# A recommender's attention layers: score blocks of 16 history columns whole, one block at a time, in place of units of 8 in a pipeline

**Profiler page.** How to read it: one execution, slowest core, us unless ns; L and a number is a source line. 1 busy time by engine, 2 the same in 40 slices (tenths; PEclk the granted TensorE clock), 3 DMA queues, 4 the chain that set the end, 5 groups by cost and what they waited for, 6 DMA issues and landing times.

```text
span 606.5 us, 7699 instructions
## 1 busy us (share of the span) xinstructions
PE 471.1 (78%) x1642; PEld 245.9 (41%) x1643; DVE 372.1 (61%) x1033; ACT 181.9 (30%) x429; POOL 438.6 (72%) x460
## 2 busy tenths in 40 slices
PE   0058979959878689695989689795998779886993
PEld 0024445425444345442545245442554335433552
DVE  7665674555663457756577557755578457846652
ACT  2011522223322134242433134222343234332431
POOL 7777777777777777777777777777777777777700
PEclk9999995666895759997799759966699869995996
DMA  5711112411113111311112111311121111211210
GB/s 79 59 29 24 28 24 28 30 26 26 28 22 28 29 26 27 25 28 28 26 24 27 29 26 27 26 27 26 28 24 27 29 26 25 27 28 24 26 5 1
DMA packets 21062, 16.67 MB, mean 27 GB/s; under 512 B 13245, under 2 KB 13745, under 8 KB 21009
## 3 DMA queue, kind: packets, MB, share of 16 engines
q0 software_dynamic: 14272, 14.64, 18.3%
q1 hardware_dynamic: 6305, 1.56, 1.3%
q10 hardware_dynamic: 432, 0.01, 0.0%
HBM read 16.18 MB, written 0.00 MB: 27 GB/s over the span
## 4 chain that ended last, share of the span: by engine, by line
POOL 27%; PE 24%; issue 23%; DVE 17%; DMA 3%; ACT 3%; DVEq 2%; POOLq 1%; ACTq 0%; SPq 0%
POOL hist L439 24%; PE p_h L667 4%; PE p_h L693 4%; DVE pooled L1067 4%; PE p_h L698 4%; PE p_score L674 3%; PE p_h L700 3%; DMA hist<-in_L_rec_hist_W,index_head 3%; DVE weighted L1063 2%; PE p_T L686 2%; DVE top L933 2%; DVE unsorted L936 2%; POOL x_rows L425 2%; POOL x_slots L432 1%; DVE x_now L918 1%
## 5 line engine op out<-in xcount | busy, mean ns | idle before, releaser
L439 POOL DMA_INDIRECT hist<-in_L_rec_hist_W,index_head x430 | 418.0, 972 | 131.6 <-issue 128.9
L667 PE MATMUL p_h<-h,w 128*64 128x512 f32 x126 | 80.2, 723 | 38.7 <-ACT h L544 38.6
L700 PE MATMUL p_h<-productT,w_product 128*128 128x512 f32 x124 | 81.2, 743 | 21.8 <-DVE productT L1089 21.8
L674 PEld LDWEIGHTS p_score<-w,h 64*128 64x128 f32 x504 | 72.3, 214 | 46.4 <-issue 26.5
L1089 DVE TENSOR_TENSOR productT<-p_T,itemT 128x512 f32<-128x512 f32 x62 | 42.9, 691 | 66.2 <-ACT histT L539 54.7
L693 PE MATMUL p_h<-itemT,w_item 64*128 x124 | 81.3, 740 | 0.0
L1067 DVE TENSOR_REDUCE pooled<-weighted 128x65 f32<-128x585 f32 x63 | 75.6, 1199 | 9.2 <-DVE weighted L1063 0.2
L698 PE MATMUL p_h<-histT,w_hist 128*128 128x512 f32 x124 | 81.2, 741 | 0.0
L674 PE MATMUL p_score<-w,h 64*128 64x2 f32 x504 | 71.6, 261 | 1.0 <-ACT h L523 1.0
L686 PE MATMUL p_T<-identity,hist 128*128 128x128 f32 x248 | 47.6, 325 | 25.4 <-DMA hist<-in_L_rec_hist_W,index_head 16.0
L533 ACT ACTIVATE p_e<-unit_scores,neg_max 128x9 f32<-128x9 f32 x63 | 17.1, 271 | 152.8 <-DVE neg_max L1055 152.8
(11 more groups left out here) (153 smaller groups left out, 420.2 us busy)
## 6 DMA issues: line engine op xcount, KB each, us to landing
hist<-in_L_rec_hist_W,index_head POOLq DMA_INDIRECT x430, 2.5
history<-in_r_history_seq SPq DMA_DIRECT2D x1, 800.0 KB, 5.1
x_rows<-in_L_rec_user_W,ids_clamped POOLq DMA_INDIRECT x8
mw_lo<-in_L_rec_mW SPq DMA_DIRECT2D x1, 128.0 KB
x_slots<-in_L_rec_item_W,ids_clamped POOLq DMA_INDIRECT x8, 5.4
mw<-in_L_rec_mW SPq DMA_DIRECT2D x1, 128.0 KB
x_rows<-in_r_user_dense SPq DMA_DIRECT2D x1, 100.0 KB
mw_pool<-in_L_rec_mW SPq DMA_DIRECT2D x1, 64.0 KB
```

The lines of the kernel that those rows point to most:

```text
L439: pool.indirect_dma_start(hist[:, unit, k, :], None, hist_W, bass.IndirectOffsetOnAxis(ap=index[:, k:k + 1], axis=0),).then_inc(semaphore, 16)
L667: nc.tensor.matmul(p_h1[0:2 * A1, :], w1[:, :], h0[:, s, :], start=True, stop=True).then_inc(layer1_done[s], 1)
L674: last = nc.tensor.matmul(p_score[:, s * UNIT + 2 * k:s * UNIT + 2 * k + 2], h1[:, s, k * P:(k + 1) * P], w2[:, :], start=True, stop=True)
L700: nc.tensor.matmul(p_h0[:, :], w_product[:, :], productT[:, s, :], start=False, stop=True).then_inc(layer0_done[s], 1)
```

**Old kernel.**

| what | value |
|---|---|
| median of 3 runs | 608.47 us (604.85 to 611.08) |
| profiled execution | 608.27 us, span 606.5 us |
| TensorE busy | 471.1 us (78%) |
| VectorE busy | 372.1 us (61%) |
| ScalarE busy | 181.9 us (30%) |
| GpSimd busy | 438.6 us (72%) |
| mean granted TensorE clock | 0.841 of full speed |
| layer 1 (L667), each of 126 instructions | 723 ns |
| layer 2 (L674), each of 504 instructions | 261 ns |
| `weighted` product (L1063), each of 63 | 680 ns |
| `pooled` sum (L1067), each of 63 | 1199 ns |

**Computes.**

```python
hist = hist_W[history_seq]                       # [1024, 200, 64]
t = i_emb[:, None, :]
feat = concatenate([hist, broadcast(t), hist * t, hist - t], -1)
h = relu(feat @ aW0 + ab0)                       # 256 -> 64
h = relu(h @ aW1 + ab1)                          # 64 -> 32
scores = (h @ aW2 + ab2)[..., 0]                 # 32 -> 1
w = softmax(where(history_seq == 0, -1e9, scores))
pooled = einsum('bl,bld->bd', w, hist)
x = concatenate([u_emb, i_emb, c_emb, d_emb, user_dense, item_dense, pooled], -1)
h = relu(x @ mW0 + mb0); h = relu(h @ mW1 + mb1)
return sigmoid((h @ mW2 + mb2)[..., 0])
```

**Patch.** Layers 1 and 2 and `flash` take the two slots of a block together: layer 1 puts the slots into two halves of the partitions of `p_h1`, layer 2 has a four-fold block-diagonal `w2` and four matmuls for 16 columns, and `flash` handles 16 columns and the running sum at once. `p_h0` has one bank per slot, and the item term is summed for both slots at the start of a block, in two row groups of the array. A block is scored and pooled before the next one's product is made; a tile is finished at its own end. The side work of VectorE (`in_first`, `in_second`) stands behind the first and the second product. `b1` and `w2` are loaded by five more small DMAs.

```diff
-            def layer1(s, g):
-                pe.wait_ge(relu1_done[1 - s], g if s == 1 else g + 1)
-                pe.wait_ge(relu0_done[s], g if s == 1 else g + 1)
-                nc.tensor.matmul(p_h1[0:2 * A1, :], w1[:, :], h0[:, s, :], start=True, stop=True).then_inc(layer1_done[s], 1)
...
+            def layer0_items(t):
+                pe.wait_ge(tile_started, t + 1)
+                pe.sem_inc(pe_passed, 1)
+                for s in range(SLOTS):
+                    rows = slice(s * D, (s + 1) * D)
+                    nc.tensor.matmul(p_h0[s][:, :].rearrange("p (k b) -> p k b", k=HALF), w_item[rows, :],
+                                     item_now[rows, :].unsqueeze(1).broadcast_to([D, HALF, P]), start=True, stop=False)
+            def layer0(s, g):
+                pe.wait_ge(copied[s], g + 1)
+                nc.tensor.matmul(p_h0[s][:, :], w_hist[:, :], histT[:, s, :], start=False, stop=False)
+                pe.wait_ge(product_ready[s], g + 1)
+                nc.tensor.matmul(p_h0[s][:, :], w_product[:, :], productT[:, s, :],
+                                 start=False, stop=True).then_inc(layer0_done[s], 1)
+            def layer1(g):
+                for s in range(SLOTS):
+                    pe.wait_ge(relu0_done[s], g + 1)
+                    last = nc.tensor.matmul(p_h1[s * 2 * A1:(s + 1) * 2 * A1, :], w1[:, :], h0[:, s, :], start=True, stop=True)
+                last.then_inc(layer1_done, 1)
+            def layer2(g):
+                pe.wait_ge(weighted_ready, g)
+                pe.wait_ge(relu1_done, g + 1)
+                scores = p_score.rearrange("p (s k c) -> p s k c", s=SLOTS, k=HALF)
+                for k in range(HALF):
+                    last = nc.tensor.matmul(scores[:, :, k, :], h1[:, k * P:(k + 1) * P], w2[:, :], start=True, stop=True)
+                last.then_inc(layer2_done, 1)
+            def pe_block(t, g, units, rows_landed, count, between):
+                for s in range(SLOTS):
+                    pe.wait_ge(rows_landed[s], count)
+                    pe.sem_inc(pe_passed, 1)
+                    transpose_rows(s, units[s])
+                    if s == 0:
+                        layer0_items(t)
+                    layer0(s, g)
+                    if s == 0:
+                        between()
+                layer1(g)
+                layer2(g)
...
+            def act_block(g, between):
+                copy_rows(0, g)
+                relu0(0, g)
+                between()
+                copy_rows(1, g)
+                relu0(1, g)
+                relu1(g)
+                put_scores(g)
+                exponentials(g)
...
+            def flash(g, unit):
...
+                nc.vector.tensor_tensor(weighted[:, 0:BLOCK, 0:D], hist[:, unit:unit + SLOTS, :, :].rearrange("p u c d -> p (u c) d"),
+                                        p_e[:, 0:BLOCK].unsqueeze(2).broadcast_to([P, BLOCK, D]),
+                                        ALU.mult).then_inc(weighted_ready, 1)
...
+                nc.vector.tensor_reduce(pooled[:, :], weighted[:, :, :].rearrange("p c d -> p d c"), op=ALU.add,
+                                        axis=AX.X).then_inc(flash_step, 1)
...
+            def dve_block(t, g, unit, in_first, in_second):
+                product(t, g, 0)
+                in_first()
+                product(t, g, 1)
+                in_second()
+                flash(g, unit)
...
-                    dve_unit(t, before + v, 0, in_first)
                     if v == 0:
-                        flash_last(before - 1)
-                        finish_tile(t)
                         start_tile(t)
-                    else:
-                        flash_unit(before + (v - 1), 1, v * SLOTS - 1)
-                        dve.sem_inc(block_pooled[v - 1], 1)
-                    dve_unit(t, before + v, 1, in_second)
-                    flash_unit(before + v, 0, v * SLOTS)
+                    dve_block(t, before + v, v * SLOTS, in_first, in_second)
+                    if v < HEAD - 2:
+                        dve.sem_inc(block_pooled[v], 1)
...
+                finish_tile(t)
```

More of the change, by code:

```diff
@@ L78, in build_recommender @@
     UNITS = HEAD * SLOTS
-    E_COLS = UNIT + 1
+    E_COLS = BLOCK + 1
     REST_PAIRS = -(-(BLOCKS - HEAD) // 2)
@@ L143, in build_recommender @@
         w1 = sb("w1", [2 * A0, 2 * A1])
-        b1 = sb("b1", [2 * A1, 1])
-        w2 = sb("w2", [2 * A1, 2])
+        b1 = sb("b1", [SLOTS * 2 * A1, 1])
+        w2 = sb("w2", [SLOTS * 2 * A1, SLOTS * 2])
         b2 = sb("b2", [P, 1])
@@ L158, in build_recommender @@
         itemT = sb("itemT", [2 * D, TILES * P])
+        item_now = sb("item_now", [2 * D, P])
         histT = sb("histT", [2 * D, SLOTS, N])
@@ L202, in build_recommender @@
         picked_flat = wrapped[:, :, :].rearrange("p t c -> p (t c)")
-        p_T, p_h0, p_h1 = bank("p_T"), bank("p_h0"), bank("p_h1")
-        p_score, p_e = bank("p_score"), bank("p_e")
+        p_T, p_h0, p_h1 = bank("p_T"), [bank(f"p_h0_{s}") for s in range(SLOTS)], bank("p_h1")
+        p_scores = bank("p_scores")
+        p_score, p_e = p_scores[:, 0:BLOCK], p_scores[:, BLOCK:BLOCK + E_COLS]
         p_misc, p_misc2, p_m0 = bank("p_misc"), bank("p_misc2"), bank("p_m0")
@@ L263, in build_recommender @@
         relu0_done = slot_sems("relu0_done")
[L264 to L267, removed]
+        layer1_done = sem("layer1_done")
+        relu1_done = sem("relu1_done")
+        layer2_done = sem("layer2_done")
+        scored = sem("scored")
         last_step = sem("last_step")
@@ L276, in build_recommender @@
         exp_ready = sem("exp_ready")
+        weighted_ready = sem("weighted_ready")
         tile_started = sem("tile_started")
@@ L315, in build_recommender @@
         MLP_LOADS = 16 * (13 + M0 // P)
-        ATTENTION_LOADS = 16 * 18
+        ATTENTION_LOADS = 16 * (23)
         @block.sync
@@ L328, in _ @@
             for h in range(2):
-                loads += [(wd[h * D:(h + 1) * D, :], aW0[3 * D:4 * D, :]),
-                          (b0[h * A0:(h + 1) * A0, :], ab0.rearrange("(p a) -> p a", a=1)),
-                          (b1[h * A1:(h + 1) * A1, :], ab1.rearrange("(p a) -> p a", a=1))]
+                loads += [(wb[h * D:(h + 1) * D, :], aW0[D:2 * D, :]),
+                          (wd[h * D:(h + 1) * D, :], aW0[3 * D:4 * D, :]),
+                          (b0[h * A0:(h + 1) * A0, :], ab0.rearrange("(p a) -> p a", a=1))]
+            for q in range(2 * SLOTS):
+                loads.append((b1[q * A1:(q + 1) * A1, :], ab1.rearrange("(p a) -> p a", a=1)))
             uncleared = len(loads)
@@ L335, in _ @@
                           (w_product[h * D:(h + 1) * D, h * A0:(h + 1) * A0], aW0[2 * D:3 * D, :]),
-                          (w1[h * A0:(h + 1) * A0, h * A1:(h + 1) * A1], aW1),
-                          (w2[h * A1:(h + 1) * A1, h:h + 1], aW2)]
+                          (w1[h * A0:(h + 1) * A0, h * A1:(h + 1) * A1], aW1)]
+            for q in range(2 * SLOTS):
+                loads.append((w2[q * A1:(q + 1) * A1, q:q + 1], aW2))
             assert 16 * len(loads) == ATTENTION_LOADS
@@ L487, in _ @@
                 act.dma_start(ids[:, n, :], per_row(table_ids)).then_inc(ids_loaded, 16)
-            for counted in (*copied, *relu0_done, *relu1_done, *scored,
+            for counted in (*copied, *relu0_done, relu1_done, scored,
                             x_taken, xT_copied, m0_ready, m1_ready, z_ready):
@@ L539, in act_unit, with relu0, relu1, put_scores @@
                 nc.scalar.activation(histT[:, s, :], p_T[:, :], ACT.Copy).then_inc(copied[s], 1)
-                relu1(1 - s, g)
-                put_scores(1 - s, g)
-                exponentials(1 - s, g * 2 + (s - 1))
+            def relu0(s, g):
                 act.wait_ge(layer0_done[s], g + 1)
-                nc.scalar.activation(h0[:, s, :], p_h0[:, :], ACT.Relu, bias=b0[:, :]).then_inc(relu0_done[s], 1)
+                nc.scalar.activation(h0[:, s, :], p_h0[s][:, :], ACT.Relu, bias=b0[:, :]).then_inc(relu0_done[s], 1)
+            def relu1(g):
+                act.wait_ge(layer1_done, g + 1)
+                nc.scalar.activation(h1[:, :], p_h1[:, :], ACT.Relu, bias=b1[:, :]).then_inc(relu1_done, 1)
+            def put_scores(g):
+                act.wait_ge(layer2_done, g + 1)
+                nc.scalar.activation(block_scores[:, 0:BLOCK], p_score, ACT.Identity, bias=b2[:, :]).then_inc(scored, 1)
+            def exponentials(g):
+                act.wait_ge(max_ready, g)
+                nc.scalar.activation(p_e, block_scores[:, :], ACT.Exp, bias=neg_max[:, :]).then_inc(exp_ready, 1)
+            def act_block(g, between):
[7 more added lines that the diff above has]
+                exponentials(g)
             def take_x(t):
@@ L594, in _ @@
                 before = act.snap(base, min_val=1, max_val=TILES * BLOCKS + 1)
[L595 to L599, removed]
+                act_block(before, lambda: take_x(t))
+                copy_pool(t)
```

(113 more changed lines are left out.)

57 lines of the change are left out of this document (15 added, 42 removed).

**After the run.** Change in run time: +10.0%.

The kernel after takes 667.96 us (666.48 to 672.97) against 609.23 us (604.85 to 611.08) before: a ratio of 1.0999, 95% interval 1.0945 to 1.1053, slower. The profiled execution spans 664.7 us. Two profiles further down are of slow executions, so only single rows of them are read: the kernel before with half of the pooled sum left out (span 610.9 us), and the kernel after with added matmuls (643.2 us at a mean granted clock of 0.927, where its three fast executions had 0.950, 0.961 and 0.950).

The account below looks back on a forecast made before the run. It took each block's chain without overlap, 73 us a tile against 68.7 of gathers, as the bound: 50 us, seven tiles, 50 and 9 of tail make 620 us; half clock adds 40 to 45. Expected 660 us, 618 to 725.

Parts of the forecast that it names:

- The gathers set the pace before, so only a longer scoring of a tile could matter.: GpSimd's gathers: 550 us of the span, 68.7 us a tile; the change loses once scoring a tile takes longer.
- A block is about 15 us at full clock and a tile 73 us, against 68.7 us of gathers.: Scoring without overlap: 15 us a block, 65 us for four with sorting and picking, 73 us with a change of tile.
- 2.1 + 9.3 = 11.4 us: Within a block: 2.1 us from second product to layer 0's end, then 9.3 us from layer 1 to the pooled sum's end.
- the change of tile: Between tiles on VectorE: 4.9 us of control and some 3 us to finish, reload and start.
- The last tile: End of the kernel: 50 us for the last tile's three blocks, before 9 us of tail.
- A third of the blocks at half clock, 4.5 us each, adds 40 to 45 us.: TensorE: five steps in a block's chain add about 4.5 us at half clock; a third of 31 blocks, 40 to 45 us.
- The 5 us of gain in the tail: After the gathers: about 5 us gained; 602 us if gathers still rule. Faster by over 1% had chance 0.08.

**Why the prediction was right.**

The main cause is the lost overlap: scoring a tile became longer than its gathers. With the wide layers kept, the pooling of a block put back beside the next block's layers and the item term freed of the tile's start, the kernel took 611.58 us, 1.0082 of the kernel before, where the change as made took 667.96 us, 1.0999.

- *The gathers set the pace before, so only a longer scoring of a tile could matter.* Right. Cutting 32.5 us of pooling out of the kernel before changed it by about 3 us (606.03 us, 0.9944); cutting 29.9 us out of the kernel after took 37.6 us off (630.36 us).
- *A block is about 15 us at full clock and a tile 73 us, against 68.7 us of gathers.* Right in kind and near in size. From the second product to the end of the pooled sum the forecast had 2.1 + 9.3 = 11.4 us; the trace has 10.85. The ReLU between layers 0 and 1 was left out without a reason, which cost nothing, as it runs beside the first slot's layer 1. At the change of tile the forecast had 7.9 us; from the pooled sum's end to the next product the trace has 7.6. The shortest stretches of the trace after add up to 72.7 us a tile: from the first product to the second 6.19, 4.33, 6.85 and 3.11 us in the four blocks, four times 10.85, and 8.8 from the pooled sums to the next products. The last tile, of three blocks, took 55.2 us from its first product to its pooled row (601.08 to 656.25), where the forecast had 50.
- *A third of the blocks at half clock, 4.5 us each, adds 40 to 45 us.* Near in size, not in place, and the agreement is in part luck: a third of 31 blocks at 4.5 us is 46.5 us. It is not whole blocks at random. A tile takes 78.07 us in place of 72.7, so 5.4 us x 8 = 43 us as an estimate. Of the 5.4 us, 3.5 lie in the second block (4.5 was forecast for a block at half clock), which runs mostly at half clock after TensorE has waited for VectorE's pooling, and 1.8 between the first two products of a tile, where half clock and the item term's wait, told below, come together. Matmuls added only to keep TensorE busy raised the granted clock from 0.806 to 0.95 and took 31.7 us off (636.24 us), and a second block took 14.7 us in place of 18.7. That is about three quarters of the missing clock; by proportion all of it would be an estimated 43 us.
- *A step that was missing:* the item term now waits for the tile's start, with TensorE idle for 11.25 us at one such start, and runs at half clock behind it (2.08 us there). This holds up the first product's sum, and with it the second product. A run that read the item term early brought the second product forward by 16.5 us over seven tiles, but gave up the two row groups of the item term and lost as much in other blocks: 668.52 us. What the gate alone costs in the whole time stays open.
- *The 5 us of gain in the tail*, should the gathers still rule, did not come. In the kernel after, the time from the start of the last gather to the end of the span grew from 30.8 to 49.9 us, since scoring had fallen behind the gathers: the last product starts 29.4 us after the last gather's start (614.77 to 644.14), where it was 9.0 before (575.67 to 584.62). With the overlap put back and the tile finished late again the kernel ended at 1.0082 of the kernel before. The shorter tail was not tried by itself.

Half clock is a second step of the same cause and not the cause by itself. With the overlap put back the kernel was granted 0.825, hardly more than the 0.806 of the kernel after, and lost under 1.3%; with the clock at 0.95 and no overlap it still lost 4.6%.

On the clock, the Trainium skill's page "TensorE: Matmul & The Clock Gate", section "HAM oscillation — how this bites in real kernels", tells of a kernel whose array waits between bursts of matmuls and starts each burst at half rate. The trace agrees at the second block of a tile, with VectorE's pooling as the wait in place of a DMA: 1.26 us of matmuls in the 4 us ahead of the fall, and the same sum at 1.12 us before it and 2.07 after. The fall ahead of the fourth block came after 3.26 us of matmuls in 4 us, and what brought that one about stays open.

**What to carry to other kernels.**

Halving the number of steps is worth nothing if the steps had been hidden. Here TensorE and VectorE both did less work, and the kernel lost 10%, since the chains of a tile's blocks, each summed through all its engines, became longer than the tile's transfers, behind which they used to hide. Before merging pipelined stages, add up one stage's chain from a place in the trace where it drains alone, and hold it against the rate of whatever sets the pace. A wait of TensorE can cost twice, as it did in the second block of each tile here: once as a wait, and once as half clock in the work behind it.

**What was not expected of the hardware.**

- Added matmuls that nobody reads made the kernel faster, 667.96 to 636.24 us.
- With shorter VectorE work TensorE's clock rose too: 0.806 to 0.846 with half of the pooled sum left out, and the kernel gained 37.6 us from 29.9 us of removed work.
- The item term of both slots took 1.13 us at full clock in two row groups of the array (the four instructions of L690 in the kernel after); without the groups it took 1.98 us at full clock and 3.78 at half. The Trainium skill's page "TensorE: Matmul & The Clock Gate", section "Part 3: Packing small matmuls — row/col tiling", says that matmuls in different row groups run at the same time. At the same half clock the kernel after has 1.97 us for the pair in a fourth block, about half of 3.78: the trace agrees.
